# Decoder block: second-half queries split a turn ahead, unit 1's shifts before the low keys, value weights staged elsewhere

**Profile.** The page is one execution under the profiler, slowest core; times in us unless marked ns, Lnnn a source line. Parts: engine busy times, 40 slices in busy tenths (PEclk is TensorE's granted clock), DMA queues, the critical chain, the costliest instruction groups (busy, mean ns, idle before and its releaser), DMA issues.

```text
span 1030.2 us, 14901 instructions
## 1 busy us (share of the span) xinstructions
PE 997.9 (97%) x5274; PEld 919.3 (89%) x5275; DVE 820.4 (80%) x1083; ACT 585.6 (57%) x766; POOL 168.5 (16%) x169
## 2 busy tenths in 40 slices
PE   8999999979999999999999999999999999999995
PEld 7979999979999999999999999989867888888884
DVE  7888446898999989999899877895768947929981
ACT  4526565544646555465664646683546837838861
POOL 3615000112121011101111000100111211221210
PEclk9999999989999999999999999999989999999998
DMA  9433879462652917447183314888359947938960
GB/s 278 128 116 121 302 250 302 115 127 74 177 106 69 207 59 191 80 128 158 50 199 71 89 40 121 293 298 311 98 133 338 356 160 241 353 129 287 359 216 8
DMA packets 107117, 183.88 MB, mean 178 GB/s; under 512 B 27936, under 2 KB 48928, under 8 KB 107058
## 3 DMA queue, kind: packets, MB, share of 16 engines
q1 hardware_dynamic: 102834, 172.64, 54.8%
q0 software_dynamic: 4224, 10.46, 4.2%
HBM read 146.94 MB, written 37.11 MB: 179 GB/s over the span
## 4 chain that ended last, share of the span: by engine, by line
PE 82%; DVE 6%; DMA 5%; issue 3%; ACT 2%; SPq 1%; POOL 0%; DVEq 0%; POOLq 0%; ACTq 0%
PE bank L585 23%; PE bank L586 23%; PE bank L587 23%; DMA qf<-scr_q 2%; PE bank L1337 2%; PE bank L1061 1%; PE bank L1063 1%; PE bank L1062 1%; PE bank L1186 1%; PE bank L1187 1%; PE bank L1162 1%; PE bank L1141 1%; PE bank L1140 1%; PE bank L1156 1%; DMA xin<-in_x 1%
## 5 line engine op out<-in xcount | busy, mean ns | idle before, releaser
L1735 DVE TENSOR_TENSOR wsl<-stage,wsh 128x2048 fp32r<-128x2048 f32 x63 | 143.7, 2291 | 23.6 <-ACT wsh L1525 19.1
L585 PE MATMUL bank<-ph,xn_h 128*128 128x400 f32 x384 | 139.1, 362 | 0.0
L585 PE MATMUL bank<-qt_h,xt_h 128*128 128x400 f32 x384 | 134.7, 351 | 0.0
L586 PE MATMUL bank<-qt_l,xt_h 128*128 128x400 f32 x384 | 132.9, 346 | 0.0
L586 PE MATMUL bank<-pl,xn_h 128*128 128x400 f32 x384 | 132.5, 345 | 0.0
L587 PE MATMUL bank<-qt_h,xt_l 128*128 128x400 f32 x384 | 132.4, 345 | 0.0
L587 PE MATMUL bank<-ph,xn_l 128*128 128x400 f32 x384 | 131.8, 343 | 0.0
L1525 ACT CAST wsh<-stage 128x2048 fp32r<-128x2048 f32 x63 | 120.5, 1919 | 13.5 <-PE bank L587 7.5
L1475 ACT ACTIVATE pa<-bank,rsr 128x400 f32<-128x400 f32 x96 | 56.7, 592 | 82.0 <-PE bank L587 81.9
L1498 ACT ACTIVATE zf<-zf,gbm 128x400 f32<-128x400 f32 x64 | 39.6, 627 | 101.6 <-DVE zf L2001 101.5
L585 PEld LDWEIGHTS bank<-ph,xn_h 128*128 128x128 f32 x384 | 72.5, 189 | 2.5 <-DVE zf L2001 0.3
(11 more groups left out here) (278 smaller groups left out, 2371.4 us busy)
## 6 DMA issues: line engine op xcount, KB each, us to landing
stage<-in_W SPq DMA_DIRECT2D x63, 1024.0 KB, 6.4
scr_q<-st SPq DMA_DIRECT2D x16, 800.0 KB, 6.5
qf<-scr_q SPq DMA_DIRECT2D x16, 800.0 KB, 6.7
scr_z<-zf SPq DMA_DIRECT2D x16, 800.0 KB, 4.4
zr<-scr_z SPq DMA_DIRECT2D x16, 800.0 KB, 6.3
rt<-in_ctxT SPq DMA_DIRECT2D x7, 1444.0 KB, 20.6
raw<-in_ctx SPq DMA_DIRECT2D x8, 768.0 KB, 6.0
raw<-in_ctx SPq DMA_DIRECT2D x8, 512.0 KB
```

Of the source, the lines that this page charges most:

```text
L585: pe.matmul(dest, lh, rh, start=start and k == 0, stop=False)
L586: pe.matmul(dest, lh, rl, start=False, stop=False)
L1735: return dve.tensor_tensor(dst, src, high.bitcast(F32), ALU.subtract)
```

**Starting point.**

| what | value |
|---|---|
| median of 3 runs | 1032.84 us (1031.59 to 1033.07) |
| profiled execution's own time | 1031.92 us |
| its span | 1030.2 us, mean granted clock 0.986 |
| busy: PE, DVE, ACT, POOL | 997.9, 820.4, 585.6, 168.5 us |
| chain of waits, share of PE | 82% |
| PE waits for dg (L1156), once | 3.6 us, until 209.2 us |
| PE waits for sums (L1162), once | 2.8 us, until 226.8 us |
| PE waits for z_l in the tail, once | 1.5 us |
| PE waits from 230 to 640 us, in all | 0.5 us |
| granted clock, 210 to 212 us and 228 to 230 us | 0.50 |
| queries load (`qf<-scr_q`), us to landing | 5.8 least, 6.7 median, 18.6 most |

**Reference program.**

```python
# x (8, 100, 512), ctx (8, 722, 512); 8 heads of 128
x = x + rg_lru(layernorm(x)) @ Wo + bo
xn, ln = norm(ctx) * g_media + b_media, norm(layernorm(x)) * g_lat + b_lat
q = ln @ Wq + bq                              # 100 queries a batch
k, v = split(concat([xn, ln], 1) @ Wkv + bkv) # 822 keys
x = x + softmax(q k^T / sqrt(128)) v @ Wo_x + bo_x
h = layernorm(x); e = argmax(sigmoid(h @ Wr + br))   # 8 experts, one a token
x = x + max_prob * gelu(h @ W1[e]) @ W2[e]
```

**Modification.**

`queries(b, 1)` goes from early in turn 2b to the end of turn 2b - 1, on ACT and on DVE. On DVE, `shifts(1)` and `weighted(0, 0)` go ahead of the four `keys_transposed` of turn 1. `wv` changes places with `wv_h`, lies where the keys' staging tile `rt` lies, and is loaded after the last keys are used; its high parts are made in ACT's turn 15, two of its four low parts between other work of DVE. The first part of `wo` is split before the tail, and `write_z(b, 0)` is issued behind the next load of queries.

```diff
+    wv = mem("wv", [P, ND, INNER])
     wv_h = mem("wv_h", [P, ND, INNER], F32R)
-    wv = mem("wv", [P, ND, INNER])
-    rt = mem.over(wv_h, "rt", [P, ND, MEDIA])
+    rt = mem.over(wv, "rt", [P, ND, MEDIA])
...
 # SyncE, in the loop over b
                 if b + 2 < B:
                     load_keys(b + 2)
-                write_z(b, 0)
-                if b + 2 < B:
                     sp.wait_ge(s_qtl, 2 * (b + 1) + 2)
                     load_queries(b + 2, 0)
+                else:
+                    sp.dma_start(wv[:], a["Wv"]...).then_inc(s_wvd, 16)
+                write_z(b, 0)
                 write_z(b, 1)
...
 # ScalarE
                         evacuate(u, 2)
-                        queries(b, 1)
                         evacuate(u, 3)
...
                     queries(b + 1, 0)
+                elif u == NU - 1:
+                    for k in range(ND):
+                        values_high(k)
...
                     exponentials(u, 1)
                     exponentials(u, 2)
+                    if g:
+                        queries(b + 1, 1)
...
             add_shift(NU - 2, 2)
-            for k in range(ND):
-                values_high(k)
             add_shift(NU - 2, 3)
             for k in range(3):
                 high_unit(k)
+            output_high(0)
...
 # VectorE
                     else:
-                        queries(b, 1)
                         first_maximum(u)
...
-                if g:
+                if u == 1:
+                    shifts(1)
+                    weighted(0, 0)
+                    for k in range(ND):
+                        keys_transposed(1, k)
+                elif g:
                     for k in range(3):
                         keys_transposed(b + 1, k)
...
                 weighted(u - 1, 2)
-                if g and b + 2 < B:
-                    rows_stats(b + 2, 0)
-                    rows_stats(b + 2, 1)
+                if g:
+                    if b + 2 < B:
+                        rows_stats(b + 2, 0)
+                        rows_stats(b + 2, 1)
+                    queries(b + 1, 1)
...
             shifts(u)
+            values_low(0)
             weighted(u - 1, 0)
...
             weighted(u - 1, 1)
+            values_low(1)
...
-            for k in range(ND):
+            for k in range(2, ND):
                 values_low(k)
             low_unit(0)
             low_unit(1)
+            output_low(0)
```

More of the change, by code:

```diff
@@ L186, in build @@
     base = mem.at
+    wv = mem("wv", [P, ND, INNER])
     wv_h = mem("wv_h", [P, ND, INNER], F32R)
-    wv = mem("wv", [P, ND, INNER])
     wv_l = mem.over(wv, "wv_l", [P, ND, INNER], F32R)
-    rt = mem.over(wv_h, "rt", [P, ND, MEDIA])
-    mrow = mem.over(wv_h, "mrow", [P, MEDIA], skip=ND * MEDIA)
-    raws = [raw, mem.over(wv_h, "raw1", [P, KC, D], skip=ND * MEDIA + -(-MEDIA // 16) * 16)]
-    assert ND * MEDIA + -(-MEDIA // 16) * 16 + KC * D <= 2 * ND * INNER
+    rt = mem.over(wv, "rt", [P, ND, MEDIA])
+    mrow = mem.over(wv, "mrow", [P, MEDIA], skip=ND * MEDIA)
+    raws = [raw, mem.over(wv_h, "raw1", [P, KC, D], skip=ND * INNER - KC * D)]
+    assert (ND + 1) * MEDIA <= ND * INNER
     base_b = base + 6 * ND * D * 4
@@ L457, in score_bank @@
         return bank[(KC * u + c) % SBANKS]
-    tail = [("V", 0), ("C", 0), ("U", 4), ("V", 1), ("O", 0), ("U", 5), ("V", 2), ("O", 1), ("U", 6), ("V", 3), ("O", 2),
[1 row of a table removed]
+    tail = [("V", 0), ("C", 0), ("U", 4), ("V", 1), ("O", 1), ("U", 5), ("V", 2), ("O", 2), ("U", 6), ("V", 3), ("O", 3),
[1 row of a table added]
             ("Y", 0), ("A", 0), ("B", 0), ("Y", 1), ("A", 1), ("B", 1), ("T", 0), ("Y", 2), ("A", 2), ("L", 0),
@@ L790, in _ @@
                     load_keys(b + 2)
-                write_z(b, 0)
-                if b + 2 < B:
                     sp.wait_ge(s_qtl, 2 * (b + 1) + 2)
                     load_queries(b + 2, 0)
+                else:
+                    sp.dma_start(wv[:], a["Wv"].rearrange("(c p) n -> p c n", p=P)).then_inc(s_wvd, 16)
+                write_z(b, 0)
                 write_z(b, 1)
@@ L802, in _ @@
             load_unit(1)
-            sp.wait_ge(s_xnl, 3 * B)
-            sp.dma_start(wv[:], a["Wv"].rearrange("(c p) n -> p c n", p=P)).then_inc(s_wvd, 16)
             sp.wait_ge(s_s, KC * NU)
@@ L1501, in values_high @@
                 act.wait_ge(s_wvd, 16)
+                act.wait_ge(s_xnl, 3 * B)
                 act.copy(wv_h[:, k, :], wv[:, k, :]).then_inc(s_wvh, 1)
             def output_high(k):
-                if k == 0:
-                    act.wait_ge(s_wod, 16)
+                act.wait_ge(s_wod, 16)
+                act.wait_ge(s_qtl, NU)
+                if k == 1:
                     act.wait_ge(s_zd[0], 16 * B)
@@ L2165, in _ @@
                 weighted(u - 1, 2)
-                if g and b + 2 < B:
-                    rows_stats(b + 2, 0)
-                    rows_stats(b + 2, 1)
-                elif not g and b + 1 < B:
+                if g:
[3 more added lines that the diff above has]
+                    queries(b + 1, 1)
+                elif b + 1 < B:
                     keys_centred(b + 1, 0)
```

**Forecast.** TensorE was taken to bound the attention stage. From 1032.8 us, stalls added 29, clock 10 and unit 1 4, less 1.5 in the tail: 1074, shaded to 1068 us, range 1046 to 1084.

**After the run.** The edit cost 4.7% of the run time.

The changed kernel takes 1082.06 us in the median of 10 runs (1072.76 to 1088.95), against 1032.98 us for the kernel before on the same chips: a ratio of 1.0466, 95% interval 1.043 to 1.0503. The ratio leaves out the slowest of the ten runs (1088.95 us), which lies over 1.5% above the fastest. The kernel is slower by 49 us. The profiled execution took 1084.99 us, with a span of 1083.3 us and a mean granted clock of 0.966.

A forecast was written before the change was run, and what follows sets the result against it.

The forecast's parts named there:

- the steady turns: Attention stage, units 2 to 15: almost nothing to give, as TensorE bounds it and its listed waits there are 0.5 us.
- The stalls: TensorE at the sums of units 3, 5, 7, 9 and 11: 4 x 4.8 + 9.5 = 29 us lost.
- a slack of 0.6 us: VectorE's last sum in the kernel before ends at 415.2 us; TensorE wants it near 415.8.
- a landing 13.9 us after issue: Second half's load of queries in an ordinary pair: lands at 410.6, so weights begin 5.4 us late, 4.8 of it stall.
- an ordinary pair: Two loads averaging 10.3 us, the easy one at its median of 6.7, the other about 13.9; stall 4.8 us.
- The clock: TensorE behind each stall: granted clock drops to half for some us, costing about 2 each, 10 us in all.
- Unit 1: dg comes 2.7 us earlier, but low keys and queries delay weighted results; the unit loses about 4 us.
- The tail: End of the kernel: the earlier value weights return 1.5 us.
- The way to a faster kernel: Queries land within 9 us, leaving 6 stalls of about a microsecond; unit 1 and tail return more: 1028 us, chance 0.06.
- The shading: Whole-kernel forecast lowered from 1074 to 1068 us, since landings may shorten.

**Why the prediction was right, and where it missed.**

**The main cause.** The kernel is slower because the second half's queries now stand ahead of the sums in the lists of ScalarE and VectorE, while their load lands 4.3 to 11.8 us after ScalarE gets there (waits of 34.4 us in 5 turns). Both work through their lists in order, so the high weights and the sums wait too, and TensorE with them. With this move alone, made in the kernel before, the time is 1080.30 us, against 1082.06 with the whole change; with the queries alone put back the kernel takes 1041.54; with the moved queries kept, but their load issued ahead of the next batch's rows, it takes 1050.12, so most of the loss hangs on when the data land. The Trainium skill, in "TensorE: Matmul & The Clock Gate", in its opening table, states that ScalarE and VectorE are strict in-order queues; the traces agree, as nothing of either engine ran in the 8 to 9 us of turn 7's gap.

**Where the change could gain.** The prediction said that the steady turns had nothing to give, as TensorE waited there for 0.5 us in all. That held: up to unit 14 the spread of the sums never comes less than 31.0 us after the one of the unit before, where the least was 30.9 us before the change, and no turn got shorter.

**The stalls.** The prediction took a slack of 0.6 us, a landing 13.9 us after issue (18.6 in turn 7), and the cast and the split behind that: 4.8 us of stall in four units, 9.5 in one, 29 us in all. In the changed kernel units 3, 5, 7 and 11 stalled for 4.48, 4.97, 9.12 and 4.64 us, within 0.4 us of that. The step that missed is unit 9: taken as an ordinary pair, its load landed only 20.25 us after issue and the stall was 11.96 us. The five come to 35.2 us. In turn 7 of the kernel before, ScalarE waited only 1.22 us for a landing 18.63 us after issue, so one of up to 17.4 us would have left no wait, and late landings hardly show in the waits there. They do show in its DMA issues, taken one load at a time; this is turn 9's, issued at 459.19 us (window 458.9 to 460.2 us):

```profile
qf<-scr_q SPq DMA_DIRECT2D x1, 800.0 KB, 15.8
```

So unit 9's load was no ordinary one before the change either, though 20.25 us could not be read from it. How late a load lands moves the time: with the move alone the five landings were 13.9, 17.0, 17.9, 15.7 and 13.7 us. Turn 7's takes 17.8 to 18.6 us in every kernel that loads the rows first, turn 9's 15.7 to 20.3 us. Why some are late was not found.

**The clock.** Some 2 us a stall, 10 in all, were forecast. TensorE's busy time rose by 12.9 us for the same matmuls; behind the first of the five stalls the granted clock was 0.50 from 301 to 305 us and 0.72 to 307 us, which is 4 x 0.50 + 2 x 0.28 = 2.6 us. Reckoned in the same way, the other four cost 3.7, 2.2, 3.4 and 2.6 us; the estimate for all five, 14.4 us, is a little above the rise in busy time.

**Unit 1.** A loss of about 4 us was forecast, from the low keys and the queries that hold back the second and fourth weighted results. The sums' spread slipped from 226.83 to 231.56 us, 4.7 us. Neither part of the change does that alone: with only the queries moved the spread comes at 230.69 us, with only the rest of the change at 228.79 us. The wait for dg fell from 3.6 to 1.0 us as foreseen, but TensorE then stood for 3.36 us ahead of unit 2's scores, which need the low keys (VectorE's last one ended at 214.43 us), and for 3.08 us for the fourth weighted result: it ran into the next things that VectorE had not done. The prediction left out why the low keys are so late. VectorE now comes to the first weighted result before the inverse sums are there and stands still for 3.78 us; before the change it had made three of the four low parts by then. VectorE's timeline:

```profile
210.33 0.57 DVE L2005 TENSOR_TENSOR zf<-bank,inv 128x400 f32<-128x400 f32 x1 [3.78 <-POOL inv L934]
210.82 3.61 DVE L1897 SCALAR_TENSOR_TENSOR xt_l<-rt,gbm,xt_h 128x722 fp32r<-128x722 f32 x4
```

TensorE's timeline:

```profile
206.61 0.94 PE L1155 MATMUL bank<-dg,ones 100*128 100x400 f32 x2 [0.98 <-DVE dg L1951]
...
214.53 0.67 PE L585 MATMUL bank<-qt_h,xt_h 128*128 128x400 f32 x1 [3.36 <-issue]
...
225.73 0.45 PE L585 MATMUL bank<-qt_h,xt_h 128*128 128x400 f32 x1 [3.08 <-DVE zf L2005]
```

**The tail.** The 1.5 us for z_l were to come back; they did not. The wait is still there (1.5 us). From the spread of unit 15's sums to the end it took 371.7 us, 372.6 before, so 0.9 us came back.

**The way to a faster kernel** was a landing within 9 us, once the store of z went out behind the next load. The shortest of the five was 13.49 us, since what precedes that load is the keys and rows of the next batch, and their order was not changed. With the load issued ahead of the rows, the five landed within 5.7 to 6.4 us, and the waits for the sums did fall to 1.5 us or less each. But the kernel took 1050.12 us, not 1028, as unit 1 gave nothing back: TensorE waited 6.3 us there for a weighted result.

**The store of z.** The prediction had no term for the cost of its new place. With the queries and unit 1's order both put back, the kernel still took 1039.31 us, 0.5% more than before, and TensorE waited 5.4 us in all for weighted results whose inverse sums came late. The changed kernel does not have this wait: from 230 to 640 us its TensorE waits for the sums alone. The losses do not simply add up: the queries' move alone costs 48.0 us, the rest of the change without it 9.2, and both together 49.

**The sum.** It forecast 1074 and was shaded to 1068 for shorter landings; measured was 1082.06, only 2 us inside the range (1046 to 1084). The shading went the wrong way. What the 1074 lacked is mostly in two terms: the stalls (35.2 us, not 29) and the clock (12.9, not 10).

**What to carry to other kernels.**

Before an operation that waits for a transfer is moved forward in an in-order engine, compare when its data land with when the engine will get there, turn by turn; if they land later, everything behind it in the list is late by the difference. Move the issue of the load first and the use of it second; here that gave back 32 of the 49 us. And an engine that runs at a slack of 0.6 us ahead of a bound one has no room even for 1.8 us of work that is merely brought forward.

**What the runs showed of the hardware.**

- A small transfer can land later when large ones were issued a moment before on another queue: with the queries and unit 1's order put back, the 1.6 KB store of the inverses took 7.61 us of waiting behind two transfers of 800 KB issued within 1.3 us ahead; in the kernel before it took 4.14 us behind one. Five of six such pairs agree, the sixth does not (5.04 against 5.22 us), and no run tried it by itself. The Trainium skill, "DMA: Bandwidth & Descriptors", Queues, rings and completion order, states that each DMA engine takes turns between the queues it has work for, packet by packet. The slower store agrees with shared engines; how the turns fall is not seen here.
- The load of queries of turn 7 was issued at 416.87 us and landed at 435.3 us, yet from 433 to 435 us the DMA engines' share was 0.00. In turn 9 the rate had fallen below 50 GB/s by 503 us, and the load landed at 511.4 us. Both landings came long after nearly all bytes had moved; what the last of them waited for stays open.
- What a stall costs behind it did not follow its length: the granted clock was at half (1.2 in place of 2.4 GHz) from 301 to 305 us behind a stall of 4.48 us, from 371 to 377 us behind one of 4.97, from 445 to 449 us behind one of 9.12, from 521 to 527 us behind one of 11.96, and from 591 to 595 us behind one of 4.64.
